# Attention on one core: the sums of a seventh key tile are added by GpSimd instead of multiplied with ones by TensorE

## The edit

POOLED goes from 6 to 7: GpSimd also adds tile 6, and TensorE multiplies only tile 7 and the total with ones. Tile 7's product now opens the PSUM bank, so the wait for the bank's last reader moves from the last unit of a half to the first unit of the next. The entry for the last unit in the plan's table of loads goes; that unit takes no fill work before or after.

```diff
--- before.py
+++ after.py
@@ -1326,7 +1326,7 @@
     MAXES = G_HEADS * KEY_TILES
     ROWS = 3 * HEAD + 2
     RING = 4
-    POOLED = 6
+    POOLED = 7
     ADDS = 2 * (POOLED - 1)
     TILES = SEQ // P
     LOADS = 2 * 16
@@ -1388,7 +1388,7 @@
         load = [2.0] * UNITS
         for e in range(UNITS):
             at = e % HALF_UNITS
-            load[e] += 4.4 * len(MIX_UNITS.get(at, ())) + {0: 8.8, 1: 5.0, HALF_UNITS - 1: 5.0}.get(at, 0.0)
+            load[e] += 4.4 * len(MIX_UNITS.get(at, ())) + {0: 8.8, 1: 5.0}.get(at, 0.0)
             load[e] += 2.0 * len(max_tiles(g, e)) if steps_next else 0.0
             load[e] += 2.0 * len(turns(b, g, e))
         limits = {HALF_UNITS - 2, R_UNIT - 1, UNITS - 2}
@@ -2110,17 +2110,16 @@
                         half, at = e // HALF_UNITS, e % HALF_UNITS
                         for kt in MIX_UNITS.get(at, ()):
                             weigh(b, n, g, half, kt)
-                        if at == HALF_UNITS - 1:
-                            wait_taken(*taken)
-                            sum_tile(n, half, POOLED)
                         if e == HALF_UNITS:
                             weigh(b, n, g, 0, KEY_TILES - 1)
+                            wait_taken(*taken)
                             sum_tile(n, 0, KEY_TILES - 1)
                         if e == HALF_UNITS + 1:
                             sum_pooled(n, 0)
                             taken = (b, g, n, "s", 0)
                         if e == 0 and has_previous(b, g):
                             weigh(b, n - 1, (g - 1) % GROUPS, 1, KEY_TILES - 1)
+                            wait_taken(*taken)
                             sum_tile(n - 1, 1, KEY_TILES - 1)
                         if e == 1 and has_previous(b, g):
                             sum_pooled(n - 1, 1)
@@ -2129,6 +2128,7 @@
             pe.wait_ge(key_ones_set, 1)
             over_batches(pe, body)
             weigh(BATCH - 1, STEPS - 1, GROUPS - 1, 1, KEY_TILES - 1)
+            pe.wait_ge(residual, (BATCH - 1) * TILES + TT)
             sum_tile(STEPS - 1, 1, KEY_TILES - 1)
             sum_pooled(STEPS - 1, 1)
             for t in range(TT, TILES):
```

## The computation

```python
scores = jnp.einsum('bhqd,bhkd->bhqk', q, k) * SCALE
attn = jax.nn.softmax(scores, axis=-1)
out = jnp.einsum('bhqk,bhkd->bhqd', attn, v)
```

## The kernel as it stood

| | before |
|---|---|
| median of 3 runs | 2909.39 us |
| profiled execution, its own time / its span | 2919.8 us / 2918.0 us |
| TensorE busy | 2654.5 us (91%) |
| VectorE busy | 1587.6 us (54%) |
| ScalarE busy | 1129.0 us (39%) |
| GpSimd busy | 955.2 us (33%) |
| mean granted TensorE clock | 0.961 |

### Its profile

How to read it: one execution, slowest core, us unless ns; L and a number is a source line. 1 busy time by engine, 2 the same in 40 slices (tenths; PEclk the granted TensorE clock), 3 DMA queues, 4 the chain that set the end, 5 groups by cost and what they waited for, 6 DMA issues and landing times. The chain is left out here.

```text
span 2918.0 us, 36494 instructions
## 1 busy us (share of the span) xinstructions
PE 2654.5 (91%) x13043; PEld 1259.6 (43%) x13043; DVE 1587.6 (54%) x2104; ACT 1129.0 (39%) x1832; POOL 955.2 (33%) x544
## 2 busy tenths in 40 slices
PE   7999979999999467999999999999999877999998
PEld 6888855555555122232323233232332223444443
DVE  4788856444474535565556665665556513443343
ACT  2323212222222113666455655566455641222221
POOL 0000000000000014778666785578666770000000
PEclk9999989999999578999999999999999998999999
DMA  4243361011020221212121121122110103000100
GB/s 155 69 138 110 115 234 39 30 41 46 29 80 24 84 71 44 73 44 79 38 73 50 48 72 36 61 73 79 38 59 33 55 1 117 30 30 29 57 29 29
DMA packets 105520, 185.55 MB, mean 64 GB/s; under 512 B 11536, under 2 KB 28048, under 8 KB 104976
## 3 DMA queue, kind: packets, MB, share of 16 engines
q1 hardware_dynamic: 100752, 178.17, 18.6%
q10 hardware_dynamic: 4608, 5.31, 0.6%
HBM read 113.86 MB, written 69.34 MB: 63 GB/s over the span
## 5 line engine op out<-in xcount | busy, mean ns | idle before, releaser
L1739 ACT ACTIVATE att_probs<-att_score_ps,att_exp_scale 128x512 f32<-128x512 f32 x1024 | 644.7, 684 | 487.5 <-PE att_score_ps L1999 475.4
L1837 DVE TENSOR_REDUCE att_row_max<-att_max_ps 128x1 f32<-128x1024 f32 x512 | 608.2, 1218 | 320.6 <-PE att_max_ps L1982 319.4
L1639 POOL TENSOR_TENSOR att_prob_sums<-att_prob_sums,att_probs 128x1024 f32<-128x1024 f32 x256 | 598.8, 2354 | 57.0 <-ACT att_probs L1739 56.4
L1999 PE MATMUL att_score_ps<-att_queries,att_keys 98*128 98x512 f16 x1024 | 329.2, 390 | 56.5 <-ACT att_probs L1739 41.0
L1982 PE MATMUL att_max_ps<-att_keys,att_queries 96*128 96x512 f16 x1024 | 303.4, 386 | 45.3 <-DMA att_keys<-att_key_rows 21.2
L943 POOL TENSOR_TENSOR ffn_var_eps<-ffn_moments,ffn_eps 128x4 f32<-128x4 f32 x16 | 3.2, 199 | 1001.9 <-DVE ffn_moments L1049 1001.9
L2012 PE MATMUL att_mix_ps<-att_probs,att_v 128*32 128x512 f32 x2048 | 275.3, 622 | 2.1 <-DVE att_z L1869 2.0
L1999 PEld LDWEIGHTS att_score_ps<-att_queries,att_keys 98*128 98x128 f16 x1024 | 81.1, 98 | 388.2 <-ACT att_probs L1739 236.0
L1635 POOL TENSOR_TENSOR att_prob_sums<-att_probs 128x1024 f32<-128x1024 f32 x64 | 149.9, 2355 | 260.5 <-ACT att_probs L1739 260.5
L976 ACT ACTIVATE ffn_gated<-ffn_gate_ps,gate_scale 128x512 f32<-128x512 f32 x96 | 66.2, 690 | 381.3 <-PE ffn_up_ps L1133 378.3
L1082 DVE TENSOR_TENSOR ffn_hidden<-ffn_up_ps,ffn_gated 128x512 f32<-128x512 f32 x88 | 60.7, 690 | 258.8 <-ACT ffn_gated L976 258.8
(11 more groups left out here) (220 smaller groups left out, 4576.4 us busy)
## 6 DMA issues: line engine op xcount, KB each, us to landing
att_x_tok<-after_stage SPq DMA_DIRECT2D x16, 1024.0 KB, 9.0
att_queries<-att_query_rows SPq DMA_DIRECT2D x32, 384.0 KB, 4.7
att_keys<-att_key_rows SPq DMA_DIRECT2D x32, 384.0 KB, 6.0
ternary_raw<-in_L_ffn_w SPq DMA_DIRECT2D x3, 2816.0 KB, 15.8
ret_x_t<-in_L_attn_x_T SPq DMA_DIRECT2D x8, 1024.0 KB, 7.3
ret_x_tok<-in_L_attn_x SPq DMA_DIRECT2D x8, 1024.0 KB, 5.4
after_stage<-ret_total SPq DMA_DIRECT2D x8, 1024.0 KB, 4.3
ffn_rows<-after_stage SPq DMA_DIRECT2D x8, 1024.0 KB, 8.0
```

Source lines behind the costliest of these rows:

```text
L1639: nc.gpsimd.tensor_tensor(sums, sums, probs[:, kt % RING, heads], ALU.add).then_inc(pooled, 1)
L1739: nc.scalar.activation(probs[:, kt % RING, PAIR * pair + i], score_ps[:, i], ACT.Exp, scale=exp_scale[:, 0:1]).then_inc(exp_made, 1)
L1837: nc.vector.tensor_reduce(row_max[:, t:t + 1], max_ps[:, t % 2], AX.XY, ALU.max, negate=True).then_inc(maxed, 1)
L1999: nc.tensor.matmul(score_ps[:, i], keys[:, g % 2, j, kt * P:(kt + 1) * P], queries[:, g % 2, j, half * CHUNK:(half + 1) * CHUNK], start=Tr ...
```

## Measured

New time over old: 1.0038, so close to no change.

The changed kernel takes 2925.29 us (median of 7 runs, 2917.27 to 2926.06), beside 2911.54 us for the kernel before (7 runs, 2908.9 to 2919.82): a ratio of 1.0038, 95% interval 1.0024 to 1.0052, or +11 us (7 to 15); the medians lie 13.75 us apart, inside that interval. It is slower, and outside the range that was given.

A forecast was written before the change was run, and what follows sets the result against it. The prediction took TensorE as the attention stage's fullest engine (388 of 420 us busy during steps with fill work). It summed -9 (removal) + 4 (late additions) + 6 (last step) to about +1: 2909 us, range 2898 to 2922.

The forecast's parts named there:

- removal of the products: In 32 half steps TensorE loses a 1.00 us sum of a key tile; about 9 us over 16 steps reach the end.
- late additions in the short half steps: GpSimd's chain has 3.9 us of room for 4.65 us; about eight halves late by 0.5 to 1 us, 4 us in all.
- in the last step: Without fill work the product already waited 1.19 us; two additions and a bias addition between them put it back about 6 us.
- the first term: First halves: next scores start about 0.4 us earlier, 1.0 us in four steps; about 9 us won over 16.
- That the score behind the sum cannot start before the exponentials: Last unit of a first half: second next score still waits for ScalarE until about 1710.65 instead of 1711.0, winning about 0.4 us.
- the 1.0 us of the steps with a second max product: First halves of the four steps with a second max product there: TensorE wins 1.0 us instead of about 0.4.
- That a step's end wins nothing: Second halves: the next score still waited 0.80 us for its max rows' DMA behind the sum, so removing the sum wins nothing.
- The additions: GpSimd, each half step: two more additions of 2.33 us before the product reading its sums; +4 us, and +6 in the last step.
- the eight halves forecast to be late: Half steps where GpSimd's longer chain delays the product reading its sums by 0.5 to 1 us each, 4 us in all.
- The strongest way to the other side: Late sums push the exponentials in all short half steps, 12 halves by 1.5 us more: 2927 us; slower overall given 0.28.

## Afterwards

### Why the prediction missed

It said: removal of the products -9 us, late additions in the short half steps +4, in the last step +6, sum +1, 2909 us with 2898 to 2922. Measured are 2925.3 us, a ratio of 1.0038 (1.0024 to 1.0052), +11 us.

The step that failed is the first term, "TensorE wins about 0.4 us [...] about 9 us over 16": in each step's first half the next score would start that much earlier, and all of it would reach the end. With the products out and the additions cut to 16 of 512 columns the kernel took 1.0008 of the time before (0.9998 to 1.0018): +2.3 us, at most 0.6 won, or 2.2 if 1.6 us that the shortened additions still cost in the last step are set aside. The local gain was there (5.5 us over the first halves), but at the steps' ends TensorE stood still where the product had kept it at work, and its clock stayed at 1.2 GHz twice as long: 6.8 us at each such fall, 3.4 us before. The main cause of the slower time is GpSimd's longer work, which nothing pays for: with the two additions per half step put in and the products kept, the kernel took 1.0024 (1.0012 to 1.0037), +7.0 us, and taking 32 us of products out returned none of it that stands clear of the noise. The two parts add up to 1.0032, within the interval of the whole.

Point by point:

- That the score behind the sum cannot start before the exponentials: right. In the first halves the stretch from the products of tile 6 with v to the product of the total (GpSimd's sums, multiplied with ones) went from 7.19 to 6.83 us, 5.5 us over the fifteen steps before the last. Only the 1.0 us of the steps with a second max product was wrong, 7.62 to about 7.2 us, 0.4 there too.
- That a step's end wins nothing: right at the high clock (5.60 to 5.54 us at one end), but too kind. Fifteen ends, each from the products of tile 6 with v to the product of the total, took 108.5 us, and 101.2 and 102.1 us in two profiles of the kernel before. The clock fell behind the same wait of 1.3 to 1.5 us with the product and without it, and no more often. With the product all 19 falls seen in four profiles lasted 3.4 us, with TensorE at work throughout; without it all 15 in four profiles lasted 6.8 us, with a pause of 0.4 to 1.4 us in their first half.
- What was not in the sum: the products had kept TensorE working where it otherwise stands. From the first to the last product of a total it is idle 124 us, not 99 to 101, and runs 65 us at 1.2 GHz, not 37 to 44. 20 to 27 us more at half the clock take back 10 to 14 us if TensorE works throughout, which is more than the 5.5 us won. The clock that every run lists agrees: over whole launches it means 244 us at 1.2 GHz with the products out and no additions (11 runs), 222 us before (21 runs). With the product kept at the steps' ends and out in the first halves it means 226 us, hardly more than before, and yet the kernel was no faster (1.0008, 0.9994 to 1.0023): where that gain of 6 us went stays open.
- The additions: +10 forecast, +7.0 measured (3.5 to 10.8). Of the eight halves forecast to be late outside the last step's own wait four were seen, 3.0 us in sum (4 forecast). In the last step the wait went from 1.19 to 5.53 us; with the last step alone as before the whole change cost 1.0015 (1.0006 to 1.0024) in place of 1.0038, so about 6.7 us, as forecast. The additions too cost some clock: 232 us at 1.2 GHz with them alone (12 runs), 220 us before (23 runs).
- The strongest way to the other side was named as late sums holding up the exponentials in all short halves. That did not happen: with the additions alone TensorE's wait behind the exponentials was 39.8 us, 40.3 before.

The Trainium skill, "TensorE: Matmul & The Clock Gate", Part 1, says that the lower level is the default and that activity releases it, at a moment that differs from run to run. The rows agree that pauses of TensorE precede the lower level and that the moment varies: the same pause of 1.44 us at the end of one step was followed by it in one profile of the kernel before and not in the other.

What stays open: which pause makes the clock fall. Twelve step ends have the same pause of 1.3 to 1.5 us, and the clock fell at three to six of them in a profile. That the missing product prolongs the low clock rests on 34 falls in eight profiles, not on a run that set the clock. The terms seen in the changed kernel's trace (first halves -5.5 us, step ends +6 to +7, last step's wait +4.3) add up to 5 or 6 us. The whole stretch from the first to the last product of a total took 1227.5 us, 11 or 5 us more than in the two profiles before (1216.2 and 1222.3). The rest was not located: outside that stretch, where nothing was changed, the two profiles before already differ by 6 us, and single executions of one kernel by 15 us (2904 to 2919 us before).

### What to carry to other kernels

Work that an engine does while it would otherwise wait is nearly free, and taking it away is worth only the part by which the next instruction can start earlier; look at what releases that instruction before counting the product's duration. On TensorE even that part can be lost: here a removed product became a pause, and stretches at 1.2 GHz that had lasted 3.4 us lasted 6.8; count idle time and low-clock time together. An engine that is busy a third of the span may be the last to finish in one short stage: price additions there, in the step with the least other work.

### What the runs showed of the hardware that was not expected

A clamp of 128x16 elements on VectorE, ahead of a reciprocal of the same size that always took 0.25 us, took 0.17 us where GpSimd was idle and up to 8.45 us where GpSimd was adding. VectorE and GpSimd in that kernel:

```profile
2366.55 8.45 DVE L1859 TENSOR_SCALAR att_recip_turned<-att_sums_turned 128x16 f32<-128x16 f32 x1
2375.04 0.25 DVE L1861 RECIPROCAL att_recip_turned<-att_recip_turned 128x16 f32<-128x16 f32 x1
```

```profile
2364.37 3.71 POOL L1660 TENSOR_TENSOR att_x_tok<-att_x_tok,att_bias_rows 128x512 f32<-128x512 f32 x3
2368.04 4.64 POOL L1636 TENSOR_TENSOR att_prob_sums<-att_probs 128x1024 f32<-128x1024 f32 x2
2372.64 2.34 POOL L1641 TENSOR_TENSOR att_prob_sums<-att_prob_sums,att_probs 128x1024 f32<-128x1024 f32 x1
```

It ended at 2375.00 us, just behind the last of five of GpSimd's instructions (2374.98), and that kernel took 1.0074 of the time before, in place of 1.0008 without the clamp. All 32 clamps of the trace follow one pattern: the 13 that started while GpSimd was idle took 0.17 us, and the 19 that started inside one of GpSimd's instructions ended 0.03 us after the end of one, 18 of them of that very one. The Trainium skill, "SBUF — State Buffer", section "SBUF: two separate sides", says that VectorE and GpSimd share a pair of ports under an exclusive lock: where an instruction of VectorE takes that pair too, whichever starts first has it for its whole instruction and the other waits. The trace agrees in 31 of the 32 cases; the clamp of 8.45 us waited through five instructions, which that section does not say. That the clamp takes the pair and the reciprocal does not is read from these times alone.
